# Places of their own for the low parts of later weights in VectorE's order

**Profile.** One profiled execution on the slowest core, in us unless ns is written; L12 is line 12 of the kernel. 1 busy time (PEld: TensorE's weight loads), 2 busy tenths in 40 slices (PEclk: granted clock), 3 DMA queues, 4 the chain that ended last, 5 costly groups with the idle time before them and its releaser, 6 DMA issues.

```text
span 515.7 us, 14288 instructions; the slowest of 8 cores (514.0 to 515.7 us)
## 1 busy us (share of the span) xinstructions
PE 458.5 (89%) x5272; PEld 276.0 (54%) x5272; DVE 333.3 (65%) x558; ACT 380.1 (74%) x707; POOL 304.3 (59%) x168
## 2 busy tenths in 40 slices
PE   2999998999899999899717999989989999999997
PEld 0354574557555666456302535765557555665663
DVE  2687696787679857713567677875665697573043
ACT  3657888889788998985613477877898879979730
POOL 7445577567665787682023555676557657878820
PEclk9999999999999999999958999999999999999999
DMA  7800140010000300100000100200000002000004
GB/s 215 255 23 1 29 138 3 17 27 3 1 2 22 125 1 3 63 2 3 1 1 0 43 1 22 63 3 1 22 22 3 1 22 64 2 3 2 3 22 143
DMA packets 10115, 17.74 MB, mean 34 GB/s; under 512 B 1344, under 2 KB 5440, under 8 KB 10048
## 3 DMA queue, kind: packets, MB, share of 16 engines
q1 hardware_dynamic: 10048, 16.83, 11.1%
HBM read 10.50 MB, written 2.10 MB: 24 GB/s over the span
## 4 chain that ended last, share of the span: by engine, by line
PE 64%; ACT 13%; DVE 9%; issue 9%; POOL 2%; DMA 1%; POOLq 0%; ACTq 0%; DVEq 0%; SPq 0%
PE g_bank L605 16%; PE s_bank L675 8%; PE s_bank L676 7%; PE m_bank L623 6%; PE o_bank L694 4%; PE o_bank L695 4%; PE o_bank L696 4%; ACT p_hi L928 4%; ACT p_f L927 4%; PE g_bank L630 4%; DVE maxes L1051 3%; PE o_bank L623 2%; PE o_bank L729 2%; PE s_bank L630 2%; DVE w_lo L1009 1%
## 5 line engine op out<-in xcount | busy, mean ns | idle before, releaser
L518 POOL TENSOR_TENSOR p_lo<-p_f,p_hi 128x1024 f16<-128x1024 f32 x126 | 269.6, 2143 | 134.7 <-ACT p_hi L928 134.5
L927 ACT ACTIVATE p_f<-s_bank 128x512 f32<-128x512 f32 x256 | 154.7, 604 | 55.5 <-PE s_bank L676 50.0
L928 ACT ACTIVATE p_hi<-s_bank 128x512 f16<-128x512 f32 x256 | 154.9, 605 | 0.0
L1051 DVE TENSOR_REDUCE maxes<-m_bank 128x1 f32<-128x512 f32 x182 | 122.1, 685 | 34.7 <-PE m_bank L623 33.6
L675 PE MATMUL s_bank<-q_a,k_a 128*128 128x512 f16 x256 | 97.0, 379 | 11.4 <-ACT p_hi L928 8.8
L694 PE MATMUL o_bank<-v,p_hi 128*128 128x65 f16 x960 | 99.3, 194 | 2.2 <-DVE o_pair L1072 1.1
L695 PE MATMUL o_bank<-v,p_hi 128*128 128x64 f16 x960 | 99.4, 193 | 0.0
L696 PE MATMUL o_bank<-v,p_lo 128*128 128x65 f16 x960 | 99.0, 193 | 0.0
L676 PE MATMUL s_bank<-q_b,k_b 128*128 128x512 f16 x256 | 96.8, 378 | 0.0
L694 PEld LDWEIGHTS o_bank<-v,p_hi 128*128 128x128 f16 x960 | 88.5, 97 | 12.5 <-issue 5.6
L695 PEld LDWEIGHTS o_bank<-v,p_hi 128*128 128x128 f16 x960 | 88.0, 99 | 7.0
(11 more groups left out here) (174 smaller groups left out, 728.8 us busy)
## 6 DMA issues: line engine op xcount, KB each, us to landing
w_in<-w_qkv SPq DMA_DIRECT2D x5, 768.0 KB, 6.0
x_f<-x SPq DMA_DIRECT2D x4, 512.0 KB, 8.4
proj_in<-w_proj SPq DMA_DIRECT2D x4, 512.0 KB, 5.7
k_b<-k_a SPq DMA_DIRECT2D x16, 128.0 KB, 2.4
q_a<-q_a SPq DMA_DIRECT2D x16, 128.0 KB, 2.3
out<-y SPq DMA_DIRECT2D x8, 256.0 KB, 2.5
y<-w_qkv SPq DMA_DIRECT2D x2, 768.0 KB, 13.2
w_in<-w_qkv SPq DMA_DIRECT2D x4, 192.0 KB, 7.0
```

What stands on the lines that cost most here:

```text
L518: pool.tensor_tensor(p_lo[:, u % 2, mt:mt + 2, :], p_f32[:, j % RING, :].rearrange("p (t n) -> p t n", t=2), p_hi[:, u % 2, mt:mt + 2, :], ...
L927: act.activation(p_f32[:, j % RING, half_cols(T % 2)], s[:, :], ACT.Exp, scale=EXP_SCALE)
L928: act.activation(p_hi[:, u % 2, T % MT, :], s[:, :], ACT.Exp, scale=EXP_SCALE).then_inc(p_made, 1)
L1051: dve.tensor_reduce(maxes[:, h, mh, nt:nt + 1], m[:, :], AX.X, ALU.max).then_inc(max_read, 1)
```

**Starting point.**

| | before |
|---|---|
| time, median of 3 runs | 519.21 us (518.22 to 535.29) |
| the profiled execution's own time | 517.22 us |
| its span (slowest core; cores 514.0 to 515.7) | 515.7 us |
| TensorE matmul busy (PE) | 458.5 us, 89% |
| TensorE weight load busy (PEld) | 276.0 us, 54% |
| ScalarE busy (ACT) | 380.1 us, 74% |
| VectorE busy (DVE) | 333.3 us, 65% |
| GpSimd busy (POOL) | 304.3 us, 59% |
| chain that ended last | PE 64%, ACT 13%, DVE 9%, issue 9% |

**Task.**

```python
qkv = jnp.einsum('oc,bcn->bon', w_qkv, xf)
q, k, v = (qkv[:, 0], qkv[:, 1], qkv[:, 2])          # after a reshape to 8 heads of 64
attn = jnp.einsum('bhdn,bhdm->bhnm', q, k) * scale
attn = jax.nn.softmax(attn, axis=-1)
out = jnp.einsum('bhnm,bhdm->bhdn', attn, v)
out = jnp.einsum('oc,bcn->bon', w_proj, out)          # then group norm, and the input is added
# second layer: h = group_norm(x); qkv = conv1x1(h, qkv_w, qkv_b); attention; x + conv1x1(h, proj_w, proj_b)
```

**Modification.** A second table, `LOW_SLOTS`, gives each of the 32 low parts of later weights its own place in VectorE's list: a slot, and 0 (ahead of the slot's maxima), 1 (behind the maxima) or 2 (the slot's end). Against the order before, 21 keep their place; 9 move from the end of a slot to the front of the same slot (three each in pair 0 of either layer, one each in pair 2's slot 7 of either layer, and one in slot 21 of layer 0's pair 2); 2 move later (in layer 0, from the end of slot 21 to behind the maxima of slot 22 in pair 1, and from the end of slot 9 to that of slot 10 in pair 2). ScalarE's list and TensorE's list stay as they are.

```diff
+LOW_SLOTS = (((19, 0), (21, 0), (23, 0), (25, 2)), ((4, 2), (6, 2), (8, 2), (10, 2)),
+             ((22, 1), (23, 2), (25, 2), (27, 2)), ((5, 2), (7, 0), (23, 2), (25, 2)),
+             ((10, 2), (11, 2), (19, 2), (21, 0)), ((8, 2), (10, 2), (12, 2), (14, 2)),
+             ((19, 0), (21, 0), (23, 0), (25, 2)), ((5, 2), (7, 0), (23, 2), (25, 2)))
...
+    LOWS_AT = {(*at, *place): (name, k) for (at, name, _), places in zip(WEIGHT_SETS, LOW_SLOTS)
+               for k, place in enumerate(places)}
+    assert [LOWS_AT[at] for at in sorted(LOWS_AT)] == in_time[2 * CT:]
...
+                        if (L, p, t, 0) in LOWS_AT:
+                            weights_low(*LOWS_AT[L, p, t, 0])
                         for m in maxes_at[t]:
                             read_maximum(of_layer(L, m))
+                        if (L, p, t, 1) in LOWS_AT:
+                            weights_low(*LOWS_AT[L, p, t, 1])
...
-                        if (L, p, t - 1) in WEIGHTS:
-                            weights_low(*WEIGHTS[L, p, t - 1])
+                        if (L, p, t, 2) in LOWS_AT:
+                            weights_low(*LOWS_AT[L, p, t, 2])
```

**Outcome.** Change in run time: -1.1%.

| | before | after |
|---|---|---|
| time, median | 519.21 us, of 3 runs | 512.63 us, of 4 runs (512.04 to 512.98) |
| ratio, 95% interval | | 0.9893 (0.9873 to 0.9912) |
| the profiled execution's own time | 517.22 us | 512.34 us |
| its span | 515.7 us | 510.8 us |
| VectorE busy | 333.3 us | 326.6 us |

The change made the kernel faster by 1.07% (0.88% to 1.27%), about 5.6 us; the two profiled spans differ by 4.9 us. The ratio, and every time given from here on, leaves out runs in which one half of the chip ran at a lower clock, and in one such trace (the six moves alone) a core of the other half is read. The page of the kernel after has these lines: the span; busy time, share and instructions of each engine; the chain that ended last; and the reductions of maxima.

The account below looks back on a forecast made before the run. The prediction took TensorE to bound the kernel almost everywhere, VectorE only in pair 0's windows. Gains of 1 us there and nothing to 0.3 us elsewhere made about 1.3 us off 519.2 us: 517.9 us, range 515.3 to 520.0 us.

Parts of the forecast that it names:

- The place: Pair 0's two windows: VectorE sets the pace only there; the first low part can start in its idle 0.93 us.
- The change removes no work: Nine low parts move ahead of maxima and two later, with no work removed; one low part took 2.34 us.
- way to the slower side: A 2.34 us low part delays TensorE's free banks; nine moves cost some 0.3 us each: 521.5 us; over 2% slower, chance 0.01.
- The size per layer: Pair 0, first low part in idle time: queue ends up to 0.9 us earlier; 0.5 us counted per layer, together 1 us.
- The bound of 2.5 us: Pair 0's two windows: TensorE loses 1.50 and 1.01 us; their sum limits what a better order can bring there.
- The other moves: Slots 7 and 21 in pair 2 and the two later moves: nothing to 0.3 us together, since VectorE has room.
- sum of 1.3 us: Whole kernel: total gain counted from the idle time in both layers and the other moves, off 519.2 us.

**Why the prediction was wrong.**

**What was measured, and its main cause.** I predicted 517.9 us, with a range of 515.3 to 520.0 us, that is 1.3 us off. The kernel took 512.63 us: faster by 1.07%, 5.6 us. In the second half of pair 0 of either layer, and at the end of pair 1 in layer 0, VectorE was behind and TensorE waited for it: in layer 0's pair 0 0.9 us for the join of the maxima (the small reduction behind which TensorE prepares the next pair) and 0.6 us for the division of a sum, in pair 1 1.8 us for the join. After the change none of these waits is left. The change brings VectorE's queue to its end earlier in two ways. It puts a low part into 0.93 us in which VectorE had sat idle, and it lets low parts meet less of GpSimd's work, for whose end they wait: all of them together took 43.74 us before and 36.76 us after. The six moves in the two pairs 0, made alone, brought 3.4 us (ratio 0.9934, 0.9892 to 0.9977), 1.67 us in each by the trace. With the low parts replaced by reductions that do not wait for GpSimd, and their lengths held at those of before, the new order took 0.9 to 1.1 us off each pair 0 (23.86 to 22.76 us on the core read). With the old order kept and the low parts shortened alone, from 6.44 to 3.68 us in a pair (4.03 us in the changed kernel), the gain was 1.46 us. Both causes are thus shown for pair 0. They overlap, since the gain ends where VectorE no longer holds TensorE up, so neither has a share of its own.

**The place was right, but not complete.** I said that TensorE bounds the kernel, that VectorE sets the pace only beside the second group of maxima in pair 0, and that the first low part would move into its idle 0.93 us. The trace after shows the low part there. VectorE set the pace at the end of layer 0's pair 1 as well, where TensorE waited 1.8 us for it.

**"The change removes no work" was the step of the mechanism that failed.** I treated the 2.34 us of a low part as its own work, and moved it unchanged; even my way to the slower side rests on that. In pair 0 four low parts took 6.91 us before and 4.36 us after. The rows had the contradiction: a median of 629 ns and a maximum of 2342 ns for one form of instruction. I read that as one long low part, but 17 of the 40 took over 1 us, and the row of the eight in tile `y`, four of them in pair 0, with a median of 1068 ns, was not among my rows. Most of the 2.34 us was waiting for GpSimd, and a wait depends on the place. The Trainium skill, in "SBUF — State Buffer", section "Who interferes with whom", says that a VectorE instruction with two SBUF inputs contends with a GpSimd instruction that reads SBUF, and that whichever issues first gets the shared ports while the other blocks fully. The traces agree: a low part begun 0.27 us behind GpSimd's subtraction took 2.28 us and ended 0.4 us behind it, and a reduction of one SBUF input took 0.54 to 0.55 us whatever GpSimd did. I did not ask what made one low part long.

**The size per layer was wrong too.** I allowed up to 0.9 us per layer for the idle time and then counted 0.5 us. It was worth 0.9 to 1.1 us by itself, once VectorE's queue is late: with the lengths held, the join of the maxima came 1.03 us earlier, and the next pair's first exponential with it. There was no reason in the rows to halve it. Of the 3.3 us of the two pairs 0 I had counted 1 us; counted in this order, about half of the rest is this halving and about half the shorter low parts.

**The bound of 2.5 us was too low.** I took it from what TensorE lost in two windows of 16 and 17 us (68 to 84 and 328 to 345 us), and the two pairs gave 3.3 us. Layer 1's window ended in the middle of TensorE's wait for the join (344.56 to 345.48 us). Behind both windows TensorE waited another 0.75 us for ScalarE, which the sum left out. From the exponential of slot 16 to the next pair's first, TensorE was idle for 2.48 us before and 0.85 us after in layer 0, and as much within 0.01 us in layer 1.

**The other moves were not worth "nothing to 0.3 us".** By the slots they brought 0.96 us in pair 1 of layer 0, 0.2 us in its pair 2 and 0.5 us in pair 2 of layer 1. I argued that VectorE has room there. On average it has, but in pair 1 two low parts of 2.27 and 2.17 us stood, with one maximum between them, ahead of the join that TensorE waited for. With one low part moved a slot later, these two took 0.55 us each. That this is the whole cause in pair 1 and pair 2 rests on the traces; no run held the lengths fixed there. My sum of 1.3 us had also taken the upper end of this term, 0.3 us, as its value.

**The way to the slower side** did not come. Its own sum was off: nine moves of 0.3 us are 2.7 us and give 521.9 us, not 521.5. From 66 to 88 us of the trace after, in layer 0's pair 0 and just beyond, TensorE's only recorded waits are 0.4 us for ScalarE and 0.2 us of its own issue; it never waits there for VectorE, though three low parts stand ahead of maxima.

**What to carry to other kernels.**

Where the longest of a form of instruction is several times its median, as 2.34 against 0.63 us here, part of it can be a wait that changes with the place: look at what the other engines were doing before you sum with it. On an engine that works in order, look for idle time just ahead of a busy stretch, and for what the waiting engine needs last; work moved into the one or away from the other counted at full value here until the second half of pair 0 was down to 22.3 us, and then at nothing. Measure a stretch to the point where the delay is paid, not to the end of a window.

**What the runs showed of the hardware.**

A subtraction with two SBUF operands on VectorE and one on GpSimd hold each other up in both directions; the one that starts later is the one that gets longer. VectorE's took 0.55 us alone and up to 2.48 us. GpSimd's took 2.13 us by the median, and 2.66 us where VectorE's, of 128 x 512 and 0.69 us long, began 0.02 us earlier. VectorE, then GpSimd, after the change:

```profile
148.30 0.69 DVE L1016 SCALAR_TENSOR_TENSOR w_lo<-proj_in,w_hi 128x512 f16<-128x512 f32 x1
```

```profile
148.32 2.66 POOL L525 TENSOR_TENSOR p_lo<-p_f,p_hi 128x1024 f16<-128x1024 f32 x1 [2.21 <-ACT p_hi L935]
```

Successive reductions of 384 elements, each 0.54 us long in the records, start 0.46 us apart, so records of such short instructions overlap and their sum is more than the time for which they hold the engine.
